# Eight-core attention and expert kernel: the gate's columns by transposing DMAs instead of TensorE transposes

### What is the reference?

```python
# per core: x is 2048 x 1024; 16 heads of 64, 4 key groups, window of +-256 and 4 global positions
q, k, v = rope(x @ Wq + bq), rope(x @ Wk + bk), x @ Wv + bv
probs = softmax(q @ k.T / 8 + mask)
x1 = layernorm(x + (probs @ v) @ Wo + bo)
logits = x1 @ gate_w.T                      # 8 experts
w, sel = top_k(logits, 2); w = softmax(w)
y = sum over the 2 chosen experts of w * (x1 @ expert_w[e].T)
out = layernorm(x1 + y)
```

### What was edited?

For tiles 0 to 10 SyncE issues, as soon as the tile is normalised, a DMA that transposes the tile from AT to XT, each 128 x 128 block by itself, ahead of the tile's store to HBM. From tile 2 on it first waits until the gate of tile t - 2 has read the XT buffer. TensorE's transposes, VectorE's copy and their turn in PSUM are gone, and the gate waits for the DMA's semaphore. The rename of `transposes_at` to `normalised_at` keeps the step numbers.

```diff
--- before.py
+++ after.py
@@ -161,7 +161,7 @@
     return tile_at(i, 9)
 
 
-def transposes_at(i):
+def normalised_at(i):
     return tile_at(i, 10)
 
 
@@ -219,8 +219,6 @@
             turn(("o", mid, 0))
         if global_keys_at(i) is not None:
             turn(("egc", *global_keys_at(i)))
-        if transposes_at(i) is not None:
-            turn(("t", transposes_at(i)))
         if second_half_at(i) is not None:
             turn(("o", second_half_at(i), 1))
         if gate_at(i) is not None:
@@ -400,6 +398,7 @@
     s_x1 = sem("x1_ready")
     s_tp = sem("x1_tail_transposed")
     s_xt = sem("x1_tail_columns_ready")
+    s_xc = [sem(f"x1_columns_landed{i}") for i in range(2)]
     s_gpf = sem("gate_tail_full")
     s_gr = sem("gate_tail_read")
     s_x1d = sem("x1_stored")
@@ -537,6 +536,12 @@
                 e.wait_ge(s_x1p, 4)
                 converted_load(5)
             e.wait_ge(s_x1, t + 1)
+            if t < 11:
+                if t >= 2:
+                    b, turn = TURN["g", t - 2]
+                    e.wait_ge(s_wf[b], turn + 1)
+                e.dma_start_transpose(XT[t % 2][:].rearrange("p (c r) -> p c r", r=128),
+                                      AT[:, 1024 * t:1024 * (t + 1)]).then_inc(s_xc[t % 2], 16)
             e.dma_start(x1_d[128 * t:128 * (t + 1), :], AT[:, 1024 * t:1024 * (t + 1)]).then_inc(s_x1d, 16)
         e.wait_ge(s_x1p, 8)
         converted_load(6)
@@ -823,19 +828,9 @@
                                ci == 0, ci == NC - 1)
             i.then_inc(s_wf[b], 1)
 
-        def row_tile_transposes(t):
-            b = take(("t", t))
-            e.wait_ge(s_x1, t + 1)
-            for ci in range(NC):
-                for s in range(2):
-                    j = 1024 * t + 128 * ci + 64 * s
-                    i = e.transpose(wt_b[b][64 * s:64 * (s + 1), 128 * ci:128 * (ci + 1)], AT[:, j:j + 64], ident)
-            i.then_inc(s_wf[b], 1)
-
         def gate(t):
             b = take(("g", t))
-            bt, turn = TURN["t", t]
-            e.wait_ge(s_wr[bt], turn + 1)
+            e.wait_ge(s_xc[t % 2], 16 * (t // 2 + 1))
             if t == 0:
                 e.wait_ge(s_gw, 16)
             for ci in range(NC):
@@ -943,8 +938,6 @@
             if i + 2 < NSTEP:
                 scores(i + 2, 0)
                 scores(i + 2, 1)
-            if transposes_at(i) is not None:
-                row_tile_transposes(transposes_at(i))
             if second_half_at(i) is not None:
                 project(second_half_at(i), 1)
             if gate_at(i) is not None:
@@ -1136,7 +1129,7 @@
         e.wait_ge(s_exf, 1)
         e.activation(EX[:], ex_p[:], AF.Exp, scale=0.125).then_inc(s_exr, 1)
         for i in range(NSTEP):
-            norm = transposes_at(i)
+            norm = normalised_at(i)
             if i > 0:
                 denominators(i - 1)
             if norm is not None:
@@ -1468,11 +1461,6 @@
             e.wait_ge(s_v, cv.n)
             step(e.max_index(RU[:, RL_MI + 8 * t:RL_MI + 8 * (t + 1)], mx, lg))
 
-        def columns_copy(t):
-            b, turn = TURN["t", t]
-            e.wait_ge(s_wf[b], turn + 1)
-            e.tensor_copy(XT[t % 2][:], wt_b[b][:]).then_inc(s_wr[b], 1)
-
         def projected(t, half):
             b, turn = TURN["o", t, half]
             e.wait_ge(s_wf[b], turn + 1)
@@ -1490,9 +1478,7 @@
             c, p = i // 8, i % 8
             mid, _ = first_half_at(i)
             _, end = first_half_at(i - 1)
-            norm, var = transposes_at(i), variance_at(i)
-            if transposes_at(i - 1) is not None:
-                columns_copy(transposes_at(i - 1))
+            norm, var = normalised_at(i), variance_at(i)
             if gate_at(i - 1) is not None:
                 gate_choice(gate_at(i - 1))
             if i > 0:
```

### Where does the old version spend its time?

The page is one execution under the profiler, slowest core; times in us unless marked ns, Lnnn a source line. Parts: engine busy times, 40 slices in busy tenths (PEclk is TensorE's granted clock), DMA queues, the critical chain, the costliest instruction groups (busy, mean ns, idle before and its releaser), DMA issues.

```text
span 526.5 us, 11289 instructions; the slowest of 8 cores (523.1 to 526.5 us)
## 1 busy us (share of the span) xinstructions
PE 463.9 (88%) x4333; PEld 244.7 (46%) x4333; DVE 324.2 (62%) x667; ACT 282.7 (54%) x396; POOL 276.2 (52%) x298
## 2 busy tenths in 40 slices
PE   0999989999999999999999995459999999999930
PEld 0756744444445445444444453425555555555510
DVE  8487766665766676667654578721211766766784
ACT  0134249998676777667789844002222354454463
POOL 8203017668687777776788890042224545544330
PEclk9999899999999999999999998559999999999985
DMA  8999923999989797629977189958457699989773
GB/s 146 175 191 193 180 98 33 110 112 109 135 124 140 120 160 128 140 37 133 206 127 165 61 266 330 299 173 270 123 144 216 193 262 279 270 258 280 218 244 120
DMA packets 27051, 91.69 MB, mean 174 GB/s; under 512 B 3376, under 2 KB 3764, under 8 KB 26104
## 3 DMA queue, kind: packets, MB, share of 16 engines
q0 software_dynamic: 12304, 44.87, 51.3%
q1 hardware_dynamic: 12968, 39.81, 23.6%
q10 hardware_dynamic: 1728, 6.29, 3.7%
HBM read 94.38 MB, written 35.39 MB: 246 GB/s over the span
## 4 chain that ended last, share of the span: by engine, by line
PE 76%; ACT 9%; DVE 6%; DMA 6%; POOL 1%; issue 1%; POOLq 0%
PE mp L1053 26%; PE wb L736 18%; ACT ES L1074 8%; PE sp L772 7%; PE pv L786 5%; PE pv L789 4%; DMA XB<-xfm 3%; PE mp_t L1036 3%; PE mp L959 3%; PE wb L743 2%; PE wb L699 2%; PE wt L832 1%; DMA ys<-YB 1%; PE mp_g L1025 1%; DMA YP<-ys,RI 1%
## 5 line engine op out<-in xcount | busy, mean ns | idle before, releaser
L618 POOL TENSOR_TENSOR ES<-ES,CB 128x256 bf16<-128x256 bf16 (+1 forms) x160 | 140.3, 888 | 110.0 <-ACT ES L1074 109.1
L1074 ACT ACTIVATE ES<-sp 128x1024 bf16<-128x1024 f32 (+2 forms) x160 | 145.9, 954 | 46.0 <-PE sp L772 45.4
L1053 PE MATMUL mp<-EW,XGT 128*128 x624 | 143.2, 384 | 0.0
L1184 ACT CAST YB<-mp 128x1024 bf16<-128x1024 f32 x39 | 39.5, 1012 | 111.9 <-PE mp L1053 107.4
L1053 PEld LDWEIGHTS mp<-EW,XGT 128*128 128x128 bf16 x624 | 60.1, 99 | 66.6 <-issue 3.4
L645 POOL DMA_INDIRECT XG<-x1s,RI x39 | 37.1, 952 | 85.4 <-PE mp_t L1036 51.3
L1672 DVE COPY XGT<-mp_t 128x1024 bf16<-128x1024 bf16 x39 | 27.0, 692 | 78.7 <-PE mp_t L1036 78.0
L786 PE MATMUL pv<-ES,VB 128*64 128x512 bf16 (+2 forms) x448 | 64.6, 314 | 0.0
L789 PE MATMUL pv<-ES,CB 128*64 128x512 bf16 (+2 forms) x448 | 61.8, 307 | 0.0
L772 PE MATMUL sp<-QP,KB 64*128 64x512 bf16 (+2 forms) x448 | 53.7, 310 | 3.1 <-ACT ES L1074 2.7
L736 PE MATMUL wb<-XB,WQ 128*64 128x512 bf16 x384 | 45.7, 380 | 0.0
(11 more groups left out here) (198 smaller groups left out, 622.2 us busy)
## 6 DMA issues: line engine op xcount, KB each, us to landing
ewb<-ewt POOLq DMA_DIRECT2D x6, 2048.0 KB, 25.6
EW<-ewb SPq DMA_DIRECT2D x6, 2048.0 KB, 18.8
ys<-YB SPq DMA_DIRECT2D x39, 256.0 KB
XR<-xstd SPq DMA_DIRECT2D x16, 512.0 KB, 9.3
out<-ZA ACTq DMA_DIRECT2D x12, 512.0 KB, 4.5
XB<-xfm POOLq DMA_DIRECT2D x8, 512.0 KB, 22.7
x1s<-AT SPq DMA_DIRECT2D x16, 256.0 KB, 11.4
EW<-ewt POOLq DMA_DIRECT2D x2, 2048.0 KB, 20.2
```

The lines of the kernel that those rows point to most:

```text
L618: e.tensor_tensor(v, v, m, ALU.mult).then_inc(s_mask, 1)
L1053: i = e.matmul(mp[a % 2][:, 512 * half:512 * (half + 1)], XGT[a % 2][:, 128 * ci:128 * (ci + 1)], EW[:, DynSlice(v + (1024 * ci + 512 * ha ...
L1074: e.activation(dst, src, AF.Exp, scale=0.125).then_inc(s_sr[n % 2], 1)
L1184: e.copy(YB[a % 2][:], mp[a % 2][:]).then_inc(s_yr, 1)
```

### How fast was the old version?

| What | Value |
|---|---|
| Time, median of 3 | 528.11 us |
| Profiled execution, its time | 528.26 us |
| Its span, slowest core | 526.5 us (523.1 to 526.5) |
| TensorE busy, whole span | 463.9 us (88%) |
| VectorE / ScalarE / GpSimd busy | 324.2 / 282.7 / 276.2 us |
| 276 to 290 us: TensorE / VectorE / ScalarE / GpSimd busy | 14.00 / 6.69 / 12.85 / 11.57 us of 14 |
| Granted TensorE clock, 143 to 305 us | 1.00 of full speed |

### What did the forecast say?

TensorE was taken to bound the kernel where the change acts: 528.1 - 6.3 for the transposes + 2 for stalled gates = 523.8, say 524 us, with a range of 520.5 to 555.

### Did it help?

Change in run time: +2.8%.

With the change the kernel takes 544.58 us (median of 4 runs; 528.11 before), a ratio of 1.0281 with a 95% interval of 1.0228 to 1.0333. Disturbed executions (one of 605.55 us here) count in the medians of this document and not in the ratios. The profiled execution took 545.65 us.

The account below looks back on a forecast made before the run.

Parts of the forecast that it names:

- The size of the stand: At the gates of tiles 0 to 10: a few transfers land late and stall the gates, 2 us taken off the gain.
- the late ones above all: Tiles of the last eight steps, issue at 298.43 us for a gate at 304.53, only 6.1 us later, should stall most.
- the unlikely side: At the gates: a transposing transfer in smaller pieces needs longer than a store beside conversions; slower by over 0.2% had 0.41.
- 0.57 us a tile: TensorE, tiles 0 to 10: removing sixteen transposes a tile gives back 0.57 us each, 6.3 us in all.
- TensorE sets the pace there: From 177 to 194 us TensorE is busy 16.68 of 17 us, so time taken from it comes back in full.
- VectorE's copy was off the path: The VectorE copy that goes with the transposes: time taken from VectorE should come back hardly at all.
- The strongest other side: TensorE 3 to 4 us late at each of eleven gates, costing about 40, ending near 562 us; slower had 0.41.

### Why was the prediction wrong?

The forecast was 524 us, faster; the kernel took 544.58 us, slower by 2.8% (ratio 1.0281, 1.0228 to 1.0333). The time lay in the stated range of 520.5 to 555, the direction was missed.

**Main cause: transfers that land after their gate.** On the slowest core TensorE, which takes its work in order, stood at four gates (tiles 1, 2, 6 and 8) for a transposing DMA, 14.8 us in total, and its clock fell at each of them. With the gates of tiles 0 to 9 one step later and ahead of the second half of the projection, and every transfer and conversion as in the change, the kernel took 528.04 us, 0.9965 of the kernel before. So the loss is the wait and what follows from it, and not the traffic. With the conversions of expert weights cut to a sixteenth and the gate left where the change has it, it took 528.18 us (0.9994). The lateness of tiles 1, 2 and 6, 12.1 of the 14.8 us, comes from those conversions: a transfer took 3.0 us with GpSimd's queue almost idle and 17.3 to 19.2 us in tile 2, where about 13 us lay between issue and gate. Tile 8 was late beside GpSimd's load of an expert, and stayed so with the conversions cut.

**The size of the stand was the step that failed.** The prediction saw the wait and priced it at 2 us for all gates together; it was 14.8 us, and some 7 us more by the clock. It argued from a plain store's landing of 11.4 us in the median and a distance of 15.3 us to the gate. That distance was read at tile 3, whose two steps are the longest; on tile 2 of the changed kernel 198.66 - 5.66 - 180.19 = 12.8 us passed from the issue until TensorE stood. And one median over all sixteen stores says little where one late transfer of eleven is enough. The most of that row, 20.0 us, was the store of tile 11, issued at 308.02 us and not touched by the change, so it was no measure either. Read tile by tile, the trace of the kernel before had the answer. Its tile 2, from the issue to the gate, and the landing of that store alone (core 4):

```profile
176.13 0.33 SPq L540 DMA_DIRECT2D x1s<-AT  x1
...
189.32 0.42 PE L736 MATMUL wb<-GWS,XT 128*64 128x8 bf16 x16
```

```profile
DMA to landing us min/median/max: 14.4/14.4/14.4
```

That is 14.4 us for a distance of 13.2. On this core the stores of tiles 1, 2, 6 and 8 took 14.5, 14.4, 12.5 and 10.3 us with 14.1, 13.2, 11.0 and 8.3 us to their gates. They are the only four of the eleven whose landing was longer than the distance, and the change's slowest core stood at just these four.

**Which tiles.** The prediction feared for the late ones above all, with their 6.1 us. Tiles 9 and 10 landed in 3.0 to 3.2 us on every core. What GpSimd's queue carries beside a tile counts more than its distance: on the slowest core it held the DMA engines for 65 to 75% of the time beside the four late transfers, for 3% beside tile 5 and for none of it beside tiles 9 and 10. With 71% beside it tile 4 landed after 8.8 us, still ahead of its gate.

**The transfer is not a store.** The prediction took a plain store as the measure and held the longer time of a transposing one for the unlikely side. With a plain copy of the same bytes to the same buffer the kernel took 528.03 us: tile 2 landed after 9.5 to 13.8 us instead of 17.3 to 19.2. In quiet moments the two are near each other (2.3 us against 3.0), so most of the difference appears only beside another queue. The packets differ: 1056 for one transposing transfer, against 144 for the copy ((14552 - 12968) / 11). The Trainium skill, page "DMA: Bandwidth & Descriptors", section on queues, rings and completion order, says that a DMA engine takes its queues in turn, packet by packet; the trace agrees in so far as the form with more packets is the later one beside the conversions. That the turns are the mechanism is inferred, not shown, and they are not one for one: from 179.9 to 199 us GpSimd's queue moved 419 packets and SyncE's 1248. The Trainium skill, page "Advanced Engine Details and Errata", section on the X-bar transpose on TRN2, says that transposing DMAs on this chip are as fast as regular ones. Here it was 3.0 against 2.3 us in quiet moments and up to 19.2 against 13.8 beside the conversions, and the measurement decides.

**The clock was not in the sum.** Of the 17.9 us that the slowest core lost between the first gate and the end of the steps, 14.8 are idle time; with the gain of 10 x 0.45 = 4.5 us put back, 17.9 + 4.5 - 14.8 = 7.6 us are left, about 1.9 for each of four stands. Read from the clock itself it is nearly the same: a mean of 0.66 over the 5 us behind a gate is 5 x (1 - 0.66) = 1.7 us. With the conversions cut, a core that waited 1.8 us kept a clock of 1.00, and one that waited 3.3 us had means of 0.54 and 0.78 over the 10 us around and behind its gate and lost 2.3 us beyond the wait. The Trainium skill, page "TensorE: Matmul & The Clock Gate", section on what's actually happening, says that the throttled clock is the default state and that activity releases it; the traces agree: the clock fell when TensorE stood and came back once it worked again (1.00, then 0.54 and 0.78, then 1.00).

**The gain was real, but over-read.** The prediction took 0.57 us a tile, from the modelled end of the matmuls before (the scores) to the modelled end of the sixteen transposes. Where no gate waits, two steps take 16.39 us in place of 16.84, 0.45 us a tile. In the kernel before, the distance of starts had it: the transposes' weight loads began at 197.63 us and those of the next projection at 198.05, 0.42 us apart. With a later gate and the cut of the conversions together, nothing waits, and the kernel takes 524.20 us beside 528.72, 4.5 us less (0.9913). That TensorE sets the pace there held; that VectorE's copy was off the path fits, since the gain is no more than TensorE's own.

**The strongest other side** came closer, a transfer in smaller pieces that is late beside the conversions, though the pieces as the reason are not shown. Its price of 562 us counted every gate as 3 to 4 us late; four of eleven waited, for 3.7 us each, and it left the clock out.

Not settled: why the cores of the changed kernel differ in the number of late transfers (one to four), and how the engines share their time between the two queues.

### What carries over to other kernels?

Before work moves from an engine to a DMA that an in-order engine waits for, list for each use the distance from issue to need and the busiest traffic of that very moment, and compare the landing of each use with its own distance, not the median of all. The slowest core sets the time, so one late transfer on one core counts in full, and a stand of two or three us can cost TensorE its clock on top. When a consumer is moved to make room, work out again who takes which buffer of a rotation: with the gate later but behind the second half of the projection, TensorE waited for PSUM buffers and the kernel took 549.07 us. Read the worth of small pipelined matmuls from the distances of starts, not from modelled ends.

### What was new about the hardware?

- A transposing DMA of 128 x 1024 bf16 from SBUF to SBUF took 3.0 us from issue to landing with the other queues quiet, and SyncE 1.22 to 1.25 us to issue there (up to 2.34 beside the conversions), where a store took 0.33.
- Beside a conversion from HBM to HBM it took up to 19.2 us, a plain copy of the same bytes at the same tile up to 13.8 us. It moved in 1056 packets against the copy's 144.
- Waits of 1.8 and 2.7 us left TensorE's clock at 1.00 on two cores. At the same gate of the same run a wait of 1.7 us on another core was followed by a mean of 0.66 over 5 us, and one of 3.3 us went with 0.54 and 0.78 in the 5 us around and behind the gate and 2.3 us of lost time. So the length of the wait alone does not decide it.
